# Gated linear attention: another order of the instructions on all engines

### What is the reference?

```python
def _gla(x, Wq, Wk, Wv, Wo, Wg, bg, Wog):
    q = (x @ Wq).reshape(B, S, H, DK)
    k = (x @ Wk).reshape(B, S, H, DK) * DK ** (-0.5)
    v = (x @ Wv).reshape(B, S, H, DV)
    alpha = jax.nn.sigmoid((x @ Wg + bg) / GATE_NORM)

    def step(state, inp):
        qt, kt, vt, at = inp
        state = at[..., None, None] * state + kt[..., None] * vt[:, :, None, :]
        out_t = jnp.einsum('bhk,bhkv->bhv', qt, state)
        return (state, out_t)
    ...
    og = jax.nn.sigmoid(x @ Wog)
    return out * og @ Wo
```

### What was edited?

The slots are gone. Each engine has a flat list of named steps for one turn of a Python loop over b from -2 to 8 (ScalarE to 9), in which steps of batches b - 2 to b + 2 stand mixed; a step whose batch does not exist is skipped. All batches are written out, so no hardware loop and no register counts are left. The turns keep their two banks but stand in a new sequence, in which z0, z1, hT and gates of batch b + 2 come within the turns of b and b + 1. GpSimd makes decay arguments up to four slots ahead; the DMA queue issues the second row of decay sums ahead of the column loads (eT). Some waits are added that the new order needs.

```diff
-        TURNS = (("hT",), ("y3", "gates"), ("z0", "z1"), ("y0", "z2", "z3"), ("sums", "z4", "z5"), ("y1", "z6", "z7"), ("v0", "v1", "og0", "og1"), ("y2",))
+        TURN_BANKS, SCORE_BANK, SCORE_BANKS = (0, 1), 4, 4
+        TURNS = (("z2", 1), ("y0", 0), ("z3", 1), ("y1", 0), ("sums", 1), ("z4", 1), ("z5", 1), ("z6", 1), ("z7", 1), ("v0", 1), ("v1", 1), ("og0", 1), ("hT", 2), ("y2", 0), ("og1", 1), ("gates", 2), ("y3", 0), ("z0", 2), ("z1", 2))
+        SEQUENCE = [(name, b + ahead) for b in range(-2, B + 1) for name, ahead in TURNS if 0 <= b + ahead < B]
+        PLACE = {turn: n for n, turn in enumerate(SEQUENCE)}
...
-        def by_batch(eng, step):
-
-            step(0, 0)
-            step(1, 1)
-            with eng.Fori(1, B // 2 - 1) as pair:
-                for par in range(2):
-                    step(pair * 2 + par, par)
-            step(B - 2, 0)
-            step(B - 1, 1)
...
+                    row(b, par, 1)
                     since(sp, S["o_ready"], (b - 1) * TPB)
...
@@ @block.gpsimd
+                def step(b):
+                    done(b, causal, 4)
+                    done(b, weigh_values, 1)
+                    done(b, weigh_values, 2)
+                    done(b - 1, power_sum)
+                    done(b + 2, power_input)
+                    done(b, causal, 5)
+                    done(b, causal, 6)
+                    done(b, causal, 7)
+                    done(b + 1, causal, 0)
+                    done(b + 1, causal, 1)
+                    done(b + 1, causal, 2)
+                    done(b + 1, weigh_values, 0)
+                    done(b + 1, causal, 3)
...
@@ @block.scalar
+                def step(b):
+                    done(b - 2, keep)
+                    done(b, gate_exps, 1)
+                    done(b, row_decays)
+                    done(b, gate_logs)
+                    done(b, decays, 2)
+                    done(b, gate_inverses)
+                    done(b + 1, queries, 0)
+                    done(b + 1, soft_logs)
+                    done(b, decays, 3)
+                    done(b, decays, 4)
+                    done(b + 1, queries, 1)
+                    done(b - 1, normalise_sum)
+                    done(b + 1, queries, 2)
+                    done(b, decays, 5)
+                    done(b, decays, 6)
+                    done(b + 1, queries, 3)
+                    done(b, decays, 7)
+                    done(b + 1, sums_out)
+                    done(b + 1, queries, 4)
+                    done(b + 1, queries, 5)
+                    done(b + 1, queries, 6)
+                    done(b + 2, normalise_input)
+                    done(b + 1, queries, 7)
+                    done(b + 1, values, 0)
+                    done(b + 1, decays, 0)
+                    done(b + 1, values, 1)
+                    done(b + 1, gate_exps, 0)
+                    done(b + 2, turned_h)
+                    done(b + 1, decays, 1)
...
@@ @block.tensor
+                def free_turn(b, name):
+
+                    n = PLACE[name, b] - len(TURN_BANKS)
+                    if n >= 0:
+                        pe.wait_ge(*read(*SEQUENCE[n]))
+                    return turn_ps(b, name)
...
+                def step(b):
+                    done(b, score_products, 3)
+                    done(b, state_product, 1)
+                    done(b, score_products, 4)
+                    done(b + 1, query_products, 2)
+                    done(b, score_products, 5)
+                    done(b, outputs, 2)
+                    done(b, state_product, 2)
+                    done(b, outputs, 3)
+                    done(b, attention_out, 0)
+                    done(b, score_products, 6)
+                    done(b + 1, query_products, 3)
+                    done(b, score_products, 7)
+                    done(b, attention_out, 1)
+                    done(b, outputs, 4)
+                    done(b + 1, decay_sums)
+                    done(b + 1, query_products, 4)
+                    done(b, outputs, 5)
+                    done(b + 1, query_products, 5)
+                    done(b + 1, query_products, 6)
+                    done(b + 1, query_products, 7)
+                    done(b + 1, value_products, 0)
+                    done(b - 1, moments)
+                    done(b + 1, score_products, 0)
+                    done(b + 1, value_products, 1)
+                    done(b + 1, gate_products, 0)
+                    done(b, outputs, 6)
+                    done(b + 2, turn_h)
+                    done(b, outputs, 7)
+                    done(b, attention_out, 2)
+                    done(b + 1, gate_products, 1)
+                    done(b + 1, score_products, 1)
+                    done(b + 2, gate_logits)
+                    done(b + 1, state_product, 0)
+                    done(b + 1, outputs, 0)
+                    done(b, attention_out, 3)
+                    done(b + 2, query_products, 0)
+                    done(b + 1, score_products, 2)
+                    done(b + 1, outputs, 1)
+                    done(b + 2, query_products, 1)
...
@@ @block.vector
+                def step(b):
+                    done(b + 1, gate_arguments)
+                    done(b, scores, 1)
+                    done(b - 1, result, 3)
+                    done(b + 2, measure_input)
+                    done(b, next_state, 0)
+                    done(b - 1, measure_sum)
+                    done(b, next_state, 1)
+                    done(b, scores, 2)
+                    done(b, mixed_outputs, 0)
+                    done(b - 1, shift_sum)
+                    done(b, scores, 3)
+                    done(b + 1, log_decays)
+                    done(b, scores, 4)
+                    done(b, next_state, 2)
+                    done(b, mixed_outputs, 1)
+                    done(b, result, 0)
+                    done(b, scores, 5)
+                    done(b, result, 1)
+                    done(b, scores, 6)
+                    done(b + 2, shift_input)
+                    done(b - 1, modulate_sum)
+                    done(b, mixed_outputs, 2)
+                    done(b + 2, modulate_input)
+                    done(b, scores, 7)
+                    done(b + 1, scores, 0)
+                    done(b, mixed_outputs, 3)
+                    done(b, result, 2)
+                    done(b - 1, add_moments)
+                    done(b + 1, cap)
...
+                for b in range(-2, B + 1):
+                    step(b)
```

More of the change, by code:

```diff
@@ L1896, in values @@
                     since(pool, S["state_ps"], b * NSTATE + c)
[L1897 to L1915, removed]
-                pool.wait_ge(S["hide_ready"], 1)
[L1917 to L1921, removed]
+                    nc.gpsimd.tensor_tensor(heads(vw[:, :]), heads(v[:, b % 2, c, :]), by_head(edec[:, b % 2, 0, c, :]), ALU.mult).then_inc(S["vw_ready"], 1)
+                pool.wait_ge(S["hide_ready"], 1)
+                def step(b):
[13 more added lines that the diff above has]
+                for b in range(-2, B + 1):
+                    step(b)
             @block.scalar
@@ L1944, in front, with normalise_sum @@
[L1944 to L1948, removed]
+                        ins = nc.scalar.activation(h[:, b % 2, c, :], X[:, b * TPB + c, :], ACT.Identity, scale=rstd[0][:, c:c + 1], bias=shift[0][:, c:c + 1])
+                    ins.then_inc(S["raw0_ready"], 1)
+                def normalise_sum(b):
+                    act.wait_ge(S["shift1_ready"], b + 1)
@@ L1949, in back, with keep @@
                     since(act, S["h4_kept"], b)
                     since(act, S["cov_ps"], b)
-                    normalise(1, b, "raw1_ready", lambda c: h4[:, c, 0:D])
-                def row_decays(b, par):
+                    for c in range(TPB):
+                        ins = nc.scalar.activation(h4[:, c, 0:D], X[:, b * TPB + c, :], ACT.Identity, scale=rstd[1][:, c:c + 1], bias=shift[1][:, c:c + 1])
+                    ins.then_inc(S["raw1_ready"], 1)
+                def keep(b):
+                    act.wait_ge(S["h4_ready"], b + 1)
+                    nc.scalar.copy(H[:, b * TPB:(b + 1) * TPB, :], h4[:, :, 0:D]).then_inc(S["h4_kept"], 1)
@@ L1955, in row_decays @@
+                def row_decays(b):
+                    par = b % 2
                     act.wait_ge(S[f"eT_in{par}"], (b - par) * 64 + 128)
                     nc.scalar.activation(eT[:, par, :, :], eT[:, par, :, :], ACT.Exp).then_inc(S["eT_ready"], 1)
[L1958 to L1982, removed]
-                    if k == 2:
-                        act.wait_ge(S["gneg_ready"], b + 1)
-                        nc.scalar.activation(gexp[:, :, :], gneg[:, :, :], ACT.Exp).then_inc(S["gexp_ready"], 1)
-                        act.wait_ge(S["gexp_ready"], b + 1)
-                        nc.scalar.activation(glog[:, :, :], gexp[:, :, :], ACT.Ln, bias=1.0).then_inc(S["glog_ready"], 1)
@@ L2017, in _, with turned_h @@
-                front(0, 0)
-                for k in range(SLOTS):
```

(151 more changed lines are left out.)

277 lines of the change are left out of this document (66 added, 211 removed).

### Where does the old version spend its time?

How to read it: one execution, slowest core, us unless ns; L and a number is a source line. 1 busy time by engine, 2 the same in 40 slices (tenths; PEclk the granted TensorE clock), 3 DMA queues, 4 the chain that set the end, 5 groups by cost and what they waited for, 6 DMA issues and landing times. The chain is left out here.

```text
span 1479.3 us, 30578 instructions
## 1 busy us (share of the span) xinstructions
PE 1262.4 (85%) x9769; PEld 921.3 (62%) x9769; DVE 1139.4 (77%) x3478; ACT 1084.8 (73%) x2412; POOL 879.4 (59%) x561
## 2 busy tenths in 40 slices
PE   3784899989998899959989889569898988989897
PEld 1552466656666677744445445347787887878787
DVE  5983677767768599733665665659999999999997
ACT  4782688878867576636676776329999999999996
POOL 2782243433335145533443443249999999999996
PEclk8995999999999999988998999869999999999999
DMA  8001000000000100022222222000000000000000
GB/s 279 1 2 72 1 2 2 2 2 1 1 30 2 44 30 16 1 108 85 89 89 65 91 72 72 15 1 3 7 5 6 4 5 4 5 4 5 4 6 6
DMA packets 32741, 45.80 MB, mean 31 GB/s; under 512 B 4916, under 2 KB 23988, under 8 KB 32248
## 3 DMA queue, kind: packets, MB, share of 16 engines
q1 hardware_dynamic: 31480, 43.98, 9.2%
q10 hardware_dynamic: 1152, 0.41, 0.1%
HBM read 42.04 MB, written 2.34 MB: 30 GB/s over the span
## 5 line engine op out<-in xcount | busy, mean ns | idle before, releaser
L2508 POOL TENSOR_TENSOR e_pair<-e_ex 128x1024 f32<-128x1024 f32 x256 | 479.1, 1908 | 12.4 <-ACT e_ex L2534 12.4
L2754 DVE SCALAR_TENSOR_TENSOR e_share<-e_pair,e_best,e_ps 128x1024 f32<-128x1024 f32 x256 | 321.9, 1269 | 3.0 <-ACT e_ps L2542 1.8
L2542 ACT ACTIVATE e_ps<-e_pair,e_norm 128x1024 f32<-128x1024 f32 x256 | 284.2, 1116 | 30.7 <-DVE e_share L2754 23.6
L2651 PE MATMUL e_ps<-ident,e_share 128*128 128x128 f32 x2048 | 244.5, 273 | 0.4 <-DVE e_share L2754 0.4
L842 POOL TENSOR_TENSOR b_prob<-b_prob,b_rec 128x1024 f32<-128x1024 f32 x64 | 121.1, 1893 | 203.7 <-DVE b_rec L1089 203.7
L2651 PEld LDWEIGHTS e_ps<-ident,e_share 128*128 128x128 f32 x2048 | 227.7, 141 | 1.8 <-issue 1.1
L860 ACT ACTIVATE b_prob<-b_ps,b_nmax 128x256 f32<-128x256 f32 x256 | 117.1, 467 | 7.4 <-DVE b_nmax L1078 7.3
L1890 POOL TENSOR_TENSOR d_decay<-d_grow,d_hide 128x512 f32<-128x512 f32 x64 | 83.2, 1312 | 47.4 <-DMA d_grow<-router_scores 47.3
L1078 DVE TENSOR_REDUCE b_nmax<-b_ps 128x4 f32<-128x1024 f32 x64 | 77.3, 1208 | 16.0 <-PE b_ps L1005 15.5
L1934 ACT ACTIVATE d_decay<-d_decay,d_nsum 128x128 f32<-128x128 f32 x256 | 80.3, 390 | 4.9 <-POOL d_decay L1890 4.9
L1968 ACT COPY d_zT<-d_ps 128x512 f32<-128x512 f32 x64 | 37.3, 585 | 58.8 <-PE d_ps L2058 58.8
(11 more groups left out here) (383 smaller groups left out, 3003.1 us busy)
## 6 DMA issues: line engine op xcount, KB each, us to landing
d_grow<-router_scores SPq DMA_DIRECT2D x32, 512.0 KB, 4.1
r_score<-token_scores SPq DMA_DIRECT2D x8, 512.0 KB, 3.9
d_eT<-router_scores SPq DMA_DIRECT2D x64, 64.0 KB, 3.1
BC<-mod_rows SPq DMA_DIRECT2D x1, 2560.0 KB, 9.3
BC<-mod_rows SPq DMA_DIRECT2D x1, 2304.0 KB, 10.1
X<-in_x SPq DMA_DIRECT2D x8, 256.0 KB, 6.4
out<-e_y SPq DMA_DIRECT2D x32, 64.0 KB, 1.5
e_wq_rows<-in_e_wq SPq DMA_DIRECT2D x1, 1024.0 KB, 7.5
```

The costliest lines, as they stand in the source:

```text
L2508: nc.gpsimd.tensor_tensor(pair[:, h % PAIR_SLOTS, :].rearrange("p (i j) -> p i j", j=NKEYS), ex[:, c % 2, 0, h, :].unsqueeze(2).to_broadca ...
L2542: nc.scalar.activation(scaled_ps(h), pair[:, h % PAIR_SLOTS, :], ACT.Copy, scale=norm[:, c % 2, h:h + 1]).then_inc(S["share_ready"], 1)
L2651: ins = nc.tensor.matmul(g_ps[:, e, :], share[:, h % SHARE_SLOTS, e * P:(e + 1) * P], ident[:, :], is_transpose=True, start=(h == 0 and e ...
L2754: dve.scalar_tensor_tensor(out=share[:, h % SHARE_SLOTS, :], in0=pair[:, h % PAIR_SLOTS, :], scalar=best[:, c % 2, h, TOPK - 1:TOPK], in1= ...
```

### How long did it take before?

| | us |
|---|---|
| median of 3 runs | 1483.64 (1481.52 to 1484.25) |
| profiled execution, own time | 1480.87 |
| profiled execution, span | 1479.3 |
| PE busy in the span | 1262.4 (85%) |
| DVE busy | 1139.4 (77%) |
| ACT busy | 1084.8 (73%) |
| POOL busy | 879.4 (59%) |

### What happened to the run time?

Run time went down by 2.9%.

The changed kernel takes 1440.83 us (median of 4, 1439.71 to 1444.10) where the kernel before takes 1483.95 us in the same comparison (1481.52 to 1489.69): a ratio of 0.971, 95% interval 0.968 to 0.974, or 43 us less.

The account below looks back on a forecast made before the run. TensorE was taken to bound the gated stage; 14 us of its idle time and some 3 us of clock, 17 in all, take 1483.6 to about 1467 us, 1447 to 1485 in 8 cases of 10.

Parts of the forecast that it names:

- TensorE as the bound: Gated stage, 700 to 940 us: TensorE busy 108.4 and 104.1 of two times 120 us, more than any other engine.
- in-order waiting as the loss: Gated stage: TensorE's idle 27.5 us of 240 were put down to engines waiting in order for each other's results.
- the waits for the mixed output and for the value copies: TensorE's value products wait 10.8 us for VectorE's mixed output, its weight loads 11.0 for ScalarE's value copies; new order spreads both.
- the sum: Whole gain: 14 us of TensorE's idle time plus some 3 us from the clock, 17 us, about 2 us per batch.
- half of the 27.5 us, 14 us: TensorE, 700 to 940 us: half of its 27.5 us of idle time taken as recovered, 14 us.
- some 3 us from a steadier clock: TensorE, 700 to 940 us: granted clock of 0.94 and 0.96, not 1; a steadier one gives some 3 us.
- keep their lengths, since their chains are the same: Fill before 685 us and drain behind 940 us were to stay as long as before.
- what TensorE puts between its value products: Score, query or out products stand between one chunk's value products and the next, spreading TensorE's two waits; no separate size.
- two layer-norm measures and two state steps: VectorE must finish these before a batch's second score; 2 us more in each of eight batches, nothing gained, gives 1500 us.

### Why the time fell by 43 us and not by 17

**The main cause** is that TensorE, which bounds this stage, hardly waits any more: its idle time in the stage fell from 46.4 to 19.7 us, and its busy time from 263.6 to 246.9 us for the same instructions. By an estimate from busy time times granted clock, nearly all of the second is the clock, which rose with it (0.94 and 0.96 in the two halves of the steady part before, 1.00 after). The largest single part is VectorE's order at a batch's end, where the modulated input and the last mixed output now come ahead of work that TensorE needs only later. With that alone in the old kernel 18 of the 43 us were gained (1462.9 against 1481.0); with that alone put back in the new kernel 16 us were lost (1456.5 against 1440.8).

**What held.** TensorE as the bound held, and so did in-order waiting as the loss: the waits for the mixed output and for the value copies, 10.8 and 6.3 us of TensorE's own from 700 to 925 us, came down to 0.4 and 2.4 in the same stretch. A third wait of the same kind, 5.1 us of TensorE's transposes for VectorE's modulated input, is gone too; the forecast did not name it. Writing out the loop, which the forecast gave nothing, gave nothing: 1483.1 us, ratio 1.002 (0.999 to 1.004).

**The step that failed** is the sum, in the size of each of its terms. Its main term was "half of the 27.5 us, 14 us" of TensorE's idle time in the steady part. From VectorE's first product of scores and decays to its last, the idle time fell from 31.0 to 7.2 us, so 23.8 us went, and in the 180 us from 700 to 880 it fell from 18.3 to 2.3. The half had no row behind it. The waits could have been followed at the batch change: in one example 0.84 us for the input stood behind VectorE's result and moments, and 1.79 for the mixed output behind these and the cap on the gates, and the waiting products needed none of the three. The move was not quite free, since the state product right behind needs the moments: with VectorE's new batch end alone in the old kernel it waited 3.2 us for them in six batches.

**The second miss** is "some 3 us from a steadier clock". Between the same two products TensorE's busy time fell from 231.4 to 221.3 us, 10.1 us, with the granted clock up from 0.95 to 1.00. The trace before had the price: 108.4 us busy at 0.94 and 104.1 at 0.96 lack 10.7 us to the full clock, by the same estimate. Two of six batch periods before were 38.4 and 38.0 us where the others were about 33.9, 8.6 us more together, and in them, behind such waits, the granted clock stood at 0.56 for 11 us and at 0.57 for 8. A wait of TensorE cost its own length and sometimes the half clock of what followed.

**The third miss** is that the fill and the drain would "keep their lengths, since their chains are the same". For the drain that nearly held: from the last product of scores and decays to the stage's end it took 12.7 us before and 11.8 after. The fill, from the stage's begin to the first such product, went from 33.3 to 26.8 us. VectorE's list is part of the reason: in the old order the cap on the gates, which waits for ScalarE, stood ahead of that product, and with the old batch end put back in the new kernel the fill took 31.4 us. ScalarE's list is another: before, it made the first decays behind its exponentials of the gates (from 683.3 us), and now ahead of them (from 679.8). The rest of it is not separated, and in the kernels that kept the old order otherwise the fill took 28.8 to 33.3 us. With the 23.8 and 10.1 us of the middle, the 6.5 and 0.9 us of the two ends make up the 41.3 us that the stage is shorter in the traces. The decay arguments are not the reason, since with GpSimd's old list in the new kernel the fill took 27.1 us and the whole 1442.8.

**The place** was named only in part. The forecast laid the gain to what TensorE puts between its value products, and took VectorE's list for the risk: two layer-norm measures and two state steps ahead of the second score were to cost 2 us a batch. That did not come; VectorE waits 2.1 us for the state products from 700 to 880 us, where it waited 12.6 before. TensorE's own list matters too: with its score products put back to one slot ahead the new kernel took 1452.7 us, 12 more. But the same look-ahead in the old order, beside VectorE's batch end and earlier value copies, gave nothing (1459.4 against 1456.6).

**What stays open** is the rest. With VectorE's batch end and the early value copies in the old order 22.5 us were gained (1456.6 against 1479.1), so some 20 of the 43 us are left, and how they divide among the fill, the turns, the scores and the other lists isn't shown. Two single moves tried there, the scores and the decays, gave nothing by themselves. The parts do not add, and no run here separates them.

The Trainium skill's page "TensorE: Matmul & The Clock Gate" (section HAM oscillation — how this bites in real kernels) tells of a matmul kernel whose bursts are parted by waits for DMA and which starts every burst at the lower clock. The trace agrees in part: 0.56 granted behind one change of batch, but 1.00 across another with the same waits, and 1.00 throughout the steady part once the waits were gone.

### What carries over to other kernels?

On an engine that feeds the bound one, look at the list between two of its results that the bound engine waits for, and move whatever it needs only later behind them; in this stage that one reorder of a few lines was worth 18 us of 1481. Price a wait that repeats by its full length when the work ahead of its releaser is free to move, and add the slow clock where the trace shows it: busy time times what the granted clock lacks to 1, here 10.7 us estimated and 10.1 measured. GpSimd's look-ahead, on an engine with slack, was worth nothing that shows (1442.8 us without it, 1440.8 with it), and a look-ahead of TensorE's scores that was worth 12 us in one layout gave nothing in another.

### What did the runs show of the hardware?

In the kernel before, TensorE waited twice at each change of batch, 0.6 to 1.0 us and then 1.8 us, with some 2.5 us from the end of one wait to that of the other. The granted clock fell at some of these changes and not at others of the same execution: 0.79 from 714 to 722 us, 0.56 from 786 to 797 and 0.57 from 894 to 902, but 1.00 from 820 to 827 and from 853 to 861. From 788 to 794 us it stood at 0.50, the lower of its two levels (1.2 and 2.4 GHz), and there a score product's two records took 1.91 to 2.08 us, against 1.02 to 1.13 at the higher one.

The written-out kernel before had the same waits, and its longest periods, 37.4 and 38.3 us, came at other batches (from 697.5 and from 837.8 us), so the order of the instructions alone does not say which change is hit. In the changed kernel with the old batch end one wait of 1.6 to 1.9 us was left at a change of batch, and the clock still fell behind two of them (0.72 from 752 to 758 us and from 878 to 884).
